# Experts' hidden blocks transposed by VectorE squares and a trip through DRAM, with second layers four blocks behind

**Trace summary.** How to read it: one execution, slowest core, us unless ns; L and a number is a source line. 1 busy time by engine, 2 the same in 40 slices (tenths; PEclk the granted TensorE clock), 3 DMA queues, 4 the chain that set the end, 5 groups by cost and what they waited for, 6 DMA issues and landing times.

```text
span 948.3 us, 21644 instructions
## 1 busy us (share of the span) xinstructions
PE 841.9 (89%) x5771; PEld 756.6 (80%) x5772; DVE 601.9 (63%) x1756; ACT 455.2 (48%) x998; POOL 515.5 (54%) x507
## 2 busy tenths in 40 slices
PE   3988888736659999999999999999999999999995
PEld 3988888635548888888888888888898878989884
DVE  4899999999934444444444444444444437888886
ACT  3665655436614343434333444343444457676762
POOL 2554445345545555555455555555555336887884
PEclk9999999959979999999999999999999999999998
DMA  7776676400012622222122222222222137888863
GB/s 234 250 267 246 241 279 230 163 23 1 1 55 79 256 72 70 71 72 74 65 73 72 72 75 69 72 72 72 72 72 72 50 130 284 327 316 324 315 233 143
DMA packets 39094, 134.33 MB, mean 142 GB/s; under 512 B 7440, under 2 KB 12944, under 8 KB 32912
## 3 DMA queue, kind: packets, MB, share of 16 engines
q1 hardware_dynamic: 19344, 89.80, 25.7%
q0 software_dynamic: 13056, 35.67, 11.7%
q10 hardware_dynamic: 6656, 8.39, 3.1%
HBM read 80.23 MB, written 53.61 MB: 141 GB/s over the span
## 4 chain that ended last, share of the span: by engine, by line
PE 78%; DVE 14%; issue 4%; ACT 1%; DMA 1%; DVEq 1%; POOL 0%; another core or an unknown queue 0%; SPq 0%; POOLq 0%; ACTq 0%
PE ps_y L1213 21%; PE ps_h L1213 20%; PE ps_ht L1325 6%; PE ps_n L1213 5%; PE ps_out L1213 4%; PE ps_z L1234 4%; PE ps_x L1308 4%; PE ps_z L1236 3%; PE ps_table L1296 3%; PE ps_q L1213 3%; DVE col_vals L1056 3%; DVE kt L868 2%; DVE xns L854 2%; PE ps_kv L1248 2%; PE ps_o L1384 1%
## 5 line engine op out<-in xcount | busy, mean ns | idle before, releaser
L1213 PE MATMUL ps_y<-w2s,hts 128*128 x1632 | 229.4, 289 | 0.1
L590 POOL DMA_INDIRECT expert_out_by_pair<-ys,pair_index x136 | 134.6, 990 | 172.7 <-issue 150.1
L1213 PE MATMUL ps_h<-w1s,xgs 128*128 x816 | 225.4, 411 | 2.8 <-DVE xgs L1104 1.2
L1213 PEld LDWEIGHTS ps_y<-w2s,hts 128*128 128x128 f32 x1632 | 204.3, 189 | 1.8 <-issue 0.3
L583 POOL DMA_INDIRECT xg<-xn_by_token,gather_index x136 | 132.2, 972 | 75.5 <-issue 60.7
L1213 PEld LDWEIGHTS ps_h<-w1s,xgs 128*128 128x128 f32 x816 | 144.2, 190 | 32.7 <-issue 7.3
L755 ACT CAST hts<-ps_ht 128x512 fp32r<-128x512 f32 x136 | 79.9, 587 | 186.8 <-PE ps_ht L1325 123.7
L1109 DVE TENSOR_TENSOR hts<-ps_ht,hts 128x512 fp32r<-128x512 f32 x136 | 94.1, 692 | 85.3 <-ACT hts L755 82.5
L1104 DVE TENSOR_TENSOR xgs<-ps_x,xgs 128x256 fp32r<-128x256 f32 x136 | 57.8, 425 | 133.7 <-ACT xgs L750 129.4
L745 ACT ACTIVATE hr<-ps_h 128x512 f32<-128x512 f32 x136 | 81.5, 599 | 108.8 <-PE ps_h L1213 95.5
L1234 PE MATMUL ps_z<-wkgs,xns 128*128 128x264 f32 x384 | 104.5, 307 | 8.0 <-DVE xns L854 8.0
(11 more groups left out here) (152 smaller groups left out, 1408.2 us busy)
## 6 DMA issues: line engine op xcount, KB each, us to landing
xn_split<-xns SPq DMA_DIRECT2D x16, 1024.0 KB, 3.8
xnb<-xn_split SPq DMA_DIRECT2D x16, 1024.0 KB
yb<-expert_out_by_pair SPq DMA_DIRECT2D x16, 1024.0 KB, 5.2
xt<-in_L_attn_x SPq DMA_DIRECT2D x16, 512.0 KB, 4.9
xn_by_token<-xn SPq DMA_DIRECT2D x16, 512.0 KB, 3.7
wraw<-in_L_ffn_W ACTq DMA_DIRECT2D x32, 256.0 KB, 3.2
xr<-in_L_attn_x SPq DMA_DIRECT2D x16, 512.0 KB, 6.8
out<-acc SPq DMA_DIRECT2D x16, 512.0 KB, 6.1
```

Source lines behind the costliest of these rows:

```text
L590: pool.indirect_dma_start(pair_dram, bass.IndirectOffsetOnAxis(ap=pair_index[:, slot], axis=0), ys[:, slot], None).then_inc(scattered[slot ...
L1213: ins = nc.tensor.matmul(out, stationary(s_), moving(m_), start=first and i == 0, stop=last and i == len(PASSES) - 1)
```

**Timings so far.**

- median of three runs: 943.88 us (943.81 to 946.94)
- span of the profiled execution: 948.3 us
- TensorE busy, matmul / weight loads: 841.9 us (89%) / 756.6 us (80%)
- VectorE / ScalarE / GpSimd busy: 601.9 us (63%) / 455.2 us (48%) / 515.5 us (54%)
- chain that ended last: TensorE 78%, VectorE 14%, issue 4%
- of it by tile: `ps_y` 21%, `ps_h` 20%, `ps_ht` 6%
- DMA in the experts' stage: some 72 GB/s

**Reference program.**

```python
def ffn(xt, Wg, W1, W2):                       # xt: 8192 x 256
    probs = softmax(xt @ Wg)                   # 8 experts
    topw, topi = top_k(probs, 2)
    topw = topw / sum(topw, axis=-1)
    combine = sum(one_hot(topi, 8) * topw[..., None], axis=1)
    h = relu(einsum('nd,edf->enf', xt, W1))    # W1: 8 x 256 x 512
    y = einsum('enf,efd->end', h, W2)          # W2: 8 x 512 x 256
    return einsum('ne,end->nd', combine, y)

xn = layernorm(x)
out = x + attention(xn) + ffn(xn)
```

**Change tried.** The four TensorE transposes and ScalarE's relu pass are taken out. VectorE now transposes `ps_h` in squares of 32 x 32 into `hq`, whose free order is (quarter, column, chunk). SyncE writes each quarter of `hq`'s partitions to DRAM (four transfers of 64 KB) and reads the block back as `ht` (one transfer of 256 KB), both in pieces of 512 bytes; the squares end up in their places, and the hidden chunk is the innermost index of `ht` and `hts`. ScalarE takes relu and the leading part of `ht` in one pass, three blocks behind, VectorE the remaining part, and the second layer runs four blocks behind; it reads `hts` with a step of four elements. The result ring `ys` falls from eight to four buffers. SyncE's loads for the next stage come after all the blocks.

```diff
 CHOICES = 2
 RING = 8
 STEP = 8
-LAYER_LAG = 2
+LAYER_LAG = 4
+TURN_LAG = 3
+HOPS = 4
+OUTS = 4
+QUADS = 4
...
+    hidden_dram = nc.dram_tensor("hidden_blocks", (HOPS, QUADS, P, P), F32, kind="Internal").ap()
...
-        hr = sb(f, "hr", [P, 2, F])
-        hts = sb(f, "hts", [P, 2, 2, FC, P], F32R)
-        ys = sb(f, "ys", [P, RING, C])
+        hq = sb(f, "hq", [P, 2, QUADS, P // QUADS, FC])
+        ht = sb(f, "ht", [P, 2, P, FC])
+        hts = sb(f, "hts", [P, 2, 2, P, FC], F32R)
+        ys = sb(f, "ys", [P, OUTS, C])
...
-        ps_x, ps_h, ps_ht, ps_y = psums(
-            ("ps_x", [P, 2, GT]), ("ps_h", [P, 2, F]), ("ps_ht", [P, 2, FC, P]), ("ps_y", [P, 2, GT]))
+        ps_x, ps_h, ps_y = psums(
+            ("ps_x", [P, 2, GT]), ("ps_h", [P, 2, F]), ("ps_y", [P, 2, GT]))
...
-            sp.wait_ge(y_copied, STEP)
+            def turns(p, k):
+                return (STEP // HOPS) * p + k // HOPS
+
+            def store_hidden(p, k):
+
+                b, hop = STEP * p + k, k % HOPS
+                sp.wait_ge(hq_ready, b + 1)
+                for a in range(QUADS):
+                    sp.dma_start(hidden_dram[hop, a].rearrange("(q j) n -> j q n", q=QUADS),
+                                 hq[a * P // QUADS:(a + 1) * P // QUADS, k % 2].rearrange("j q i c -> j q (i c)")
+                                 ).then_inc(hq_stored[hop], 16)
+
+            def load_hidden(p, k):
+
+                b, hop = STEP * p + k, k % HOPS
+                sp.wait_ge(hq_stored[hop], 16 * QUADS * (turns(p, k) + 1))
+                sp.sem_inc(sp_passed, 1)
+                wait(sp, h_split, b - 1)
+                sp.dma_start(ht[:, k % 2].rearrange("p (q i) c -> p q (i c)", q=QUADS),
+                             hidden_dram[hop].rearrange("q p n -> p q n")).then_inc(ht_in[hop], 16)
+
+            def hop_step(p, last):
+                for k in range(STEP):
+                    store_hidden(p, k)
+                    if not is_zero(p) or k > 0:
+                        load_hidden(p + (k - 1) // STEP, (k - 1) % STEP)
+
+            blocks(sp, hop_step)
+            load_hidden(NB // STEP - 1, STEP - 1)
...
             for s in range(B):
                 sp.dma_start(kvb[:, s].bitcast(F32), kv_dram[s]).then_inc(kvb_in, 16)
...
-                pool.indirect_dma_start(pair_dram, bass.IndirectOffsetOnAxis(ap=pair_index[:, slot], axis=0), ys[:, slot], None
+                pool.indirect_dma_start(pair_dram, bass.IndirectOffsetOnAxis(ap=pair_index[:, slot], axis=0), ys[:, slot % OUTS], None
...
-            def relu_h(b, k):
-                act.wait_ge(h_ready, b + 1)
-                wait(act, h_turned, b - 1)
-                nc.scalar.activation(hr[:, k], ps_h[:, k], ACT.Relu).then_inc(h_relu, 1)
...
-            def leading_h(b, k):
-                act.wait_ge(h_turned, b + 1)
+            def hops_in(p, k):
+                return 16 * ((STEP // HOPS) * p + k // HOPS + 1)
+
+            def leading_h(p, k):
+
+                b, hop = STEP * p + k, k % HOPS
+                act.wait_ge(ht_in[hop], hops_in(p, k))
                 wait(act, y_ready, b - 1)
-                nc.scalar.copy(hts[:, k, HI], ps_ht[:, k]).then_inc(h_hi, 1)
+                nc.scalar.activation(hts[:, k % 2, HI], ht[:, k % 2], ACT.Relu).then_inc(h_hi, 1)
...
                     b = STEP * p + k
-                    relu_h(b, k % 2)
                     if not (last and k == STEP - 1):
                         leading_xg(b + 1, (k + 1) % 2)
-                    leading_h(b, k % 2)
+                    if not is_zero(p) or k >= TURN_LAG:
+                        leading_h(p + (k - TURN_LAG) // STEP, (k - TURN_LAG) % STEP)
 
             blocks(act, step)
+            for k in range(STEP - TURN_LAG, STEP):
+                leading_h(NB // STEP - 1, k)
...
+            def turn_hidden(p, k):
+
+                b, hop = STEP * p + k, k % HOPS
+                dve.wait_ge(h_ready, b + 1)
+                wait(dve, hq_stored[(k - 2) % HOPS], 16 * QUADS * ((STEP // HOPS) * p + (k - 2) // HOPS + 1))
+                nc.vector.transpose(out=hq[:, k % 2].rearrange("p q i c -> p c q i"),
+                                    in_=ps_h[:, k % 2].rearrange("p (c q j) -> p c q j", c=FC, q=QUADS)).then_inc(hq_ready, 1)
+
             def rest_of_h(b, k):
+
                 dve.wait_ge(h_hi, b + 1)
-                nc.vector.tensor_tensor(hts[:, k, LO], ps_ht[:, k], hts[:, k, HI].bitcast(F32), ALU.subtract).then_inc(h_split, 1)
-
-            def copy_y(b, slot):
+                nc.vector.scalar_tensor_tensor(out=hts[:, k % 2, LO].rearrange("p n c -> p (n c)"),
+                                               in0=ht[:, k % 2].rearrange("p n c -> p (n c)"), scalar=0.0,
+                                               in1=hts[:, k % 2, HI].bitcast(F32).rearrange("p n c -> p (n c)"),
+                                               op0=ALU.max, op1=ALU.subtract).then_inc(h_split, 1)
+
+            def copy_y(p, k):
+                b, slot = STEP * p + k, k % RING
                 dve.wait_ge(y_ready, b + 1)
-
-                nc.vector.tensor_copy(ys[:, slot], ps_y[:, slot % 2, 0:C]).then_inc(y_copied, 1)
+                wait(dve, scattered[(k - OUTS) % RING], 16 * ((STEP // RING) * p + (k - OUTS) // RING + 1))
+                nc.vector.tensor_copy(ys[:, slot % OUTS], ps_y[:, slot % 2, 0:C]).then_inc(y_copied, 1)
...
                 for k in range(STEP):
                     b = STEP * p + k
                     ahead = k + RING
+                    turn_hidden(p, k)
                     if not (last and ahead >= STEP):
                         stage_gather(p + ahead // STEP, ahead % STEP)
                     if not (last and k == STEP - 1):
                         rest_of_xg(b + 1, (k + 1) % 2)
+                    if not is_zero(p) or k >= TURN_LAG:
+                        rest_of_h(b - TURN_LAG, (k - TURN_LAG) % STEP)
                     if not is_zero(p) or k >= LAYER_LAG:
-                        copy_y(b - LAYER_LAG, (k - LAYER_LAG) % RING)
+                        copy_y(p + (k - LAYER_LAG) // STEP, (k - LAYER_LAG) % STEP)
                     stage_pair(p, k)
-                    rest_of_h(b, k % 2)
 
             blocks(dve, step)
-            for b in range(NB - LAYER_LAG, NB):
-                copy_y(b, b % RING)
+            for i in range(LAYER_LAG):
+                b = NB - LAYER_LAG + i
+                if i + LAYER_LAG - TURN_LAG < LAYER_LAG:
+                    rest_of_h(b + LAYER_LAG - TURN_LAG, (b + LAYER_LAG - TURN_LAG) % STEP)
+                copy_y(NB // STEP - 1, b % STEP)
...
             def first_layer(b, k, e):
                 pe.wait_ge(xg_split, b + 1)
-                wait(pe, h_relu, b - 1)
+                wait(pe, hq_ready, b - 1)
                 for h in range(HALVES):
                     ins = product(ps_h[:, k], lambda i: xgs[:, k, i, h], lambda i: w1s[:, i, e, h, :], h == 0, h == HALVES - 1)
                 ins.then_inc(h_ready, 1)
-
-            def turn_hidden(b, k):
-                pe.wait_ge(h_relu, b + 1)
-                wait(pe, h_split, b - 1)
-                for f_ in range(FC):
-                    ins = nc.tensor.transpose(ps_ht[:, k, f_], hr[:, k, f_ * P:(f_ + 1) * P], ident[:, :])
-                ins.then_inc(h_turned, 1)
 
             def second_layer(b, k, e):
                 pe.wait_ge(h_split, b + 1)
                 wait(pe, y_copied, b - 1)
                 for f_ in range(FC):
-                    ins = product(ps_y[:, k, 0:C], lambda i: hts[:, k, i, f_], lambda i: w2s[:, i, e, f_, :], f_ == 0, f_ == FC - 1)
+                    ins = product(ps_y[:, k, 0:C], lambda i: hts[:, k, i, :, f_], lambda i: w2s[:, i, e, f_, :], f_ == 0, f_ == FC - 1)
                 ins.then_inc(y_ready, 1)
...
                         turn_gathered(p + (k + 1) // STEP, (k + 1) % STEP)
                     if k - LAYER_LAG in of:
                         second_layer(b - LAYER_LAG, (k - LAYER_LAG) % 2, of[k - LAYER_LAG])
-                    turn_hidden(b, k % 2)
...
```

More of the change, by code:

```diff
@@ L274, in block_kernel @@
             sem("gather_staged"), sem("pair_staged"), [sem(f"gathered{k}") for k in range(RING)], [sem(f"scattered{k}") for k in range(RING)])
-        pool_passed, pe_passed = sem("pool_passed"), sem("pe_passed")
+        pool_passed, pe_passed, sp_passed = sem("pool_passed"), sem("pe_passed"), sem("sp_passed")
         xg_turned, xg_hi, xg_split = sem("xg_turned"), sem("xg_hi"), sem("xg_split")
-        h_ready, h_relu, h_turned, h_hi, h_split = (
-            sem("h_ready"), sem("h_relu"), sem("h_turned"), sem("h_hi"), sem("h_split"))
+        h_ready, hq_ready, h_hi, h_split = (
+            sem("h_ready"), sem("hq_ready"), sem("h_hi"), sem("h_split"))
+        hq_stored = [sem(f"hq_stored{k}") for k in range(HOPS)]
+        ht_in = [sem(f"ht_in{k}") for k in range(HOPS)]
         y_ready, y_copied = sem("y_ready"), sem("y_copied")
```

**Estimate beforehand.** The prediction took TensorE's instruction stream to bound the experts' stage and summed 944 - 91 (transposes) + 122 (weight loads) + 30 (waits) + 5 (attention's first loads) = 1010 us, range 890 to 1110 us.

**Effect.** Change in run time: +12.8%.

The changed kernel takes 1065.57 us (median of four runs, 1064.23 to 1068.51), the kernel before 945.41 us beside it: ratio 1.128, 95% interval 1.1253 to 1.1307. It is slower by 120 us; 66 us had been forecast, and the range of 890 to 1110 us holds the time.

A forecast was written before the change was run, and what follows sets the result against it.

The forecast's parts named there:

- TensorE's stream bounds the experts' stage: Experts' stage: TensorE has no gaps, VectorE and ScalarE have slack, so TensorE's instruction stream bounds the 136 blocks.
- The four transposes give at most 91 us: TensorE's stream: taking out the four hidden transposes saves 0.67 us a block, at most 91 us over 136 blocks.
- 1024 pieces of 512 bytes a block take 1.6 to 3.3 us, and 30 us are lost to waits: Trip through DRAM: pieces need 1.6 to 3.3 us a block, most likely hidden by the lag; 30 us added for waiting blocks.
- 5 us for the attention's first loads: End of the experts' stage: the attention's first loads queue behind the last hidden block, adding 5 us.
- If the step is free, 865 us: Strongest opposing case: weight loads unslowed by the step, transfers hidden, most of 91 us saved, 865 us; faster given 0.25.
- the loads: Second layer's weight loads, read with a 16-byte step: 0 to 1.5 us more a block, taken as 0.9 us, 122 us in all.

**Why the prediction was right in its direction and short in its size.**

The main cause of the slowdown is the second layer's stationary operand. In the new layout its columns lie 16 bytes apart, and a weight load then takes nearly twice as long: twelve loads and their matmuls take 2.89 us of TensorE's stream instead of 1.52 us, which over 136 blocks is 136 x 1.37 = 186 us. The kernel before with this layout alone, without squares, trip or lag, took 1113.1 us, 167 us more; the changed kernel with the step taken out of the loads took 957.6 us, 108 us less than its 1065.6 us (less than 186, because other waits then come to light, below). With columns 8 bytes apart the kernel before took 946.4 us, no more than with contiguous ones. So it isn't a step as such that costs, and it is not the trip's traffic: two columns in 16 bytes are loaded at the full rate, one is not. The Trainium skill, page SBUF — State Buffer, "Specifications (TRN2)", says that SBUF is read in lines of 16 bytes, and that full bandwidth needs at least two hits in a line. The loads agree: 1.51 us for twelve at two columns to 16 bytes, about 2.9 us at one.

The prediction's steps, one by one:

- **TensorE's stream bounds the experts' stage.** Right, and more so after: it is busy 100% of the time from 420 to 520 us, against 97.8% before.
- **The four transposes give at most 91 us.** Too much. They were priced at 0.67 us from a block with a gap of 0.30 us behind them. In an ordinary block the next first layer starts 0.36 us after them, so they are worth 136 x 0.36 = 49 us.
- **1024 pieces of 512 bytes a block take 1.6 to 3.3 us, and 30 us are lost to waits.** The DMA engines' share rose from 0.22 of 3.5 us to 0.65 of 4.42 us, that is by 2.1 us a block: within the bounds. The waits did not come: from 320 to 760 us TensorE has no wait at all, so this term is 0.
- **5 us for the attention's first loads.** The wait was 3.8 us, on `xnb`, between the last second layer and the first query.
- **If the step is free, 865 us.** Not so with this change. With the step out of the loads and the trip kept, the kernel took 957.6 us. In four blocks of every eight TensorE reads a second expert's number into a register (the longer lag brings this; before, in two of eight), and these reads stood open in the shorter stream: with the second reads left out, which lets some second layers use the wrong expert, it took 921.4 us. That is 24 us under the kernel before, and how much of it is the squares' and the trip's stays open, because the kernel before still has its own second reads. The 865 us also rested on the price of the transposes: with 49 us instead of 91 it would have been some 42 us higher. What the rest of the distance is, and how much of it lies in the passes of ScalarE and VectorE, which took the step over in that run, was not tried.

The errors partly cancel: the transposes and the loads made the forecast 42 and 64 us too low, the waits made it 30 us too high, and so did some 23 us of savings that the sum left out and that are taken apart here.

The experts' stage, from its first `ps_h` to the first query `ps_q`, by the starts in the two traces:

| part of the stage | before | after |
|---|---|---|
| first blocks, with no second layer behind them | 2 blocks, 8.1 us | 4 blocks, 16.6 us |
| from there to the start of the last first layer | 133 blocks, 485.3 us | 131 blocks, 581.7 us |
| from there to the first query | 6.6 us | 19.2 us |
| sum | 500.0 us | 617.5 us |

The difference of 118 us, with measured sizes: weight loads +186; transposes -49; first layers and input transposes -12, since they take 1.53 us before the second layer starts where they took 1.62 us; the wait for `xnb` +4. The longer blocks of the kernel before, gone under the longer stream, are -20 (485.3 us where 133 x 3.50 = 465.5): of every eight blocks the last and the first two are longer, and the first two are those with a second read. Blocks of 4.46 us among those of 4.42 are +3. The beginning is +6: four first layers now pass before the first second layer, and they take 10.5 us more than at the ordinary pace, where two took 4.1 us more before. In that time TensorE idles between them, at a mean granted clock of 0.64 from 267 to 285 us; six matmuls of the first three blocks take 2.92 us (the level of 1.2 GHz) instead of 1.66 us. The beginning and the end of the stage after, by timeline:

```profile
267.23 2.92 PE L1269 MATMUL ps_h<-w1s,xgs 128*128 x6 [1.09 <-DVE xgs L1142]
269.94 0.63 PE L1364 MATMUL ps_x<-ident,xg 128*128 128x128 f32 x2
271.69 2.92 PE L1269 MATMUL ps_h<-w1s,xgs 128*128 x6 [1.11 <-DVE xgs L1142]
...
283.83 1.66 PE L1269 MATMUL ps_h<-w1s,xgs 128*128 x6 [1.33 <-DVE xgs L1142]
...
285.47 3.05 PE L1269 MATMUL ps_y<-w2s,hts 128*128 x12
...
865.54 1.57 PE L1269 MATMUL ps_h<-w1s,xgs 128*128 x6
866.94 14.05 PE L1269 MATMUL ps_y<-w2s,hts 128*128 x60
884.77 3.44 PE L1269 MATMUL ps_q<-xnb,wqs 128*128 128x512 f32 x8 [3.78 <-DMA xnb<-xn_split]
```

**What to carry to other kernels.**

When a new layout puts an index innermost, look at who reads it as weights: 136 x 12 loads at one column in 16 bytes cost 186 us here, more than three times what taking away 544 transposes gave, while two columns in 16 bytes cost nothing. Price an instruction that is to leave a pipelined stream by the distance from start to start in several ordinary blocks, not by its length or by one block with a gap. And a stream that gets shorter can uncover what was hidden beside it: here a second register read in four blocks of every eight, worth 36 us at a period of some 3.3 us, where such reads in two more blocks of eight at 3.5 us cost some 3 us.

**What the runs showed of the hardware that was not expected.**

- The same step costs the other engines too. ScalarE's pass over 128 x 512 took 0.64 us with contiguous operands and 1.15 us when it read 16 bytes apart; its copy from PSUM took 0.59 us contiguous and 1.08 us when it wrote to SBUF so. VectorE's pass for the remaining part went from 0.69 to 1.08 us.
- VectorE's transpose in 32 x 32 squares of 128 x 512 from PSUM, written 16 bytes apart, took 1.12 us; with contiguous writes it was not tried.
- The pieces of 512 bytes took 2.1 us x 16 / 1024 = 33 ns each on a DMA engine, an estimate from the DMA engines' share; the rows of 1 KB of gather and scatter took 51 ns by the same reckoning (11.7% of 16 engines' 948.3 us for 34816 rows): half the bytes, two thirds of the time.
